# The small steps of layer 1's table, one to four tiles later in three queues

### What does this kernel compute?

```python
h = relu(layernorm(x));  support = h @ weight0            # layer 0, N=3125 nodes, D=256
x = x + segment_sum(support[src] * edge_weight, dst) + bias0      # 50000 edges
h = relu(layernorm(x));  xt = einsum('ni,rio->rno', h, weight1)   # layer 1, R=8 relations
x = x + relu(segment_sum(xt[edge_type, dst], src) + bias1)
```

### What does the change do?

Steps of `table_part` are put later in their queues; no instruction is added or removed, and all waits stay as they are.

| Step | Tile before | Tile after |
|---|---|---|
| `rstd`, VectorE | 8 | 10 |
| `shift`, VectorE | 9 | 11 |
| `h_ring`, ScalarE | 9 | 10 |
| transposes, TensorE | 12 | 13 |
| `hT_hi`, ScalarE | 14 | 15 |
| `hT_lo`, VectorE | 15 | 19 |
| half products, TensorE | 17 to 24 | 18 to 25 |
| copies to `stage1`, ScalarE | 20 to 26 | 21 to 27 |
| TAIL | 27 | 28 |

```diff
-    TAIL = 27
+    TAIL = 28
...
-                    if t == READY[k] + 9:
+                    if t == READY[k] + 10:
                         _, (off,) = nc.values_load_multi_w_load_instructions(
...
-                    if t == READY[k] + 14:
+                    if t == READY[k] + 15:
                         act.wait_ge(s_tp[1], k + 1)
...
-                        if t == READY[k] + 20 + 2 * g:
+                        if t == READY[k] + 21 + 2 * g:
...
-                    if t == READY[k] + LAG + 4:
+                    if t == READY[k] + LAG + 6:
                         dve.wait_ge(s_std[1], k + 1)
...
-                    if t == READY[k] + LAG + 5:
+                    if t == READY[k] + LAG + 7:
                         dve.wait_ge(s_recip, k + 1)
...
-                    if t == READY[k] + 15:
+                    if t == READY[k] + 19:
                         dve.wait_ge(s_hT[1], k + 1)
...
-                    if t == READY[k] + 12:
+                    if t == READY[k] + 13:
                         pe.wait_ge(s_h[1], k + 1)
...
-                    half = t - READY[k] - 17
+                    half = t - READY[k] - 18
```

### Where does the old version spend its time?

The page is one execution under the profiler, slowest core; times in us unless marked ns, Lnnn a source line. Parts: engine busy times, 40 slices in busy tenths (PEclk is TensorE's granted clock), DMA queues, the critical chain, the costliest instruction groups (busy, mean ns, idle before and its releaser), DMA issues.

```text
span 1353.0 us, 25033 instructions
## 1 busy us (share of the span) xinstructions
PE 1026.3 (76%) x5291; PEld 738.2 (55%) x5291; DVE 1017.9 (75%) x3498; ACT 772.1 (57%) x2116; POOL 916.5 (68%) x919
## 2 busy tenths in 40 slices
PE   2588767778778857889899999677777667677766
PEld 2477656656566735667677777444444433333433
DVE  8899769999898898778687765777777765555554
ACT  4899948889788446767677753676766500000000
POOL 1587847777777677666566540777777777777775
PEclk9799979999999979999999999899999987877786
DMA  4011123333333654455556584333333334444442
GB/s 140 2 26 34 30 77 102 101 99 100 105 101 103 90 158 132 148 174 157 156 152 188 152 144 139 100 104 104 105 106 105 105 108 118 116 121 117 116 121 87
DMA packets 83474, 150.16 MB, mean 111 GB/s; under 512 B 18262, under 2 KB 56756, under 8 KB 83380
## 3 DMA queue, kind: packets, MB, share of 16 engines
q0 software_dynamic: 42336, 109.27, 31.1%
q1 hardware_dynamic: 41044, 39.77, 8.8%
HBM read 115.90 MB, written 32.99 MB: 110 GB/s over the span
## 4 chain that ended last, share of the span: by engine, by line
PE 31%; DVE 20%; issue 12%; POOL 11%; ACT 11%; DMA 10%; DVEq 3%; ACTq 0%; POOLq 0%; SPq 0%
POOL rows L428 11%; PE bank L1250 10%; DMA rows<-table,idx 8%; ACT oh_f L468 8%; PE bank L1269 8%; PE bank L1402 7%; PE bank L1241 5%; DVE x_sb L884 4%; DVE oh_m L869 3%; DVE oh_t L819 3%; DVE oh_p L809 2%; DVEq L876 1%; DMA x_sb<-in_x_dram 1%; DVE scan L637 1%; DVE oh_m L872 1%
## 5 line engine op out<-in xcount | busy, mean ns | idle before, releaser
L412 POOL DMA_INDIRECT rows<-table,idx_ring x440 | 437.2, 994 | 197.6 <-issue 118.3
L428 POOL DMA_INDIRECT rows<-table,idx x392 | 374.6, 956 | 163.3 <-issue 99.7
L1269 PE MATMUL bank<-rows,oh_m 128*128 x880 | 331.7, 480 | 138.9 <-DMA rows<-table,idx 64.5
L1250 PE MATMUL bank<-rows,oh_m 128*128 128x256 f32 x880 | 282.9, 407 | 113.1 <-DVE x_sb L884 111.7
L884 DVE TENSOR_TENSOR x_sb<-x_sb,bank 128x256 f32 x880 | 362.9, 412 | 7.4 <-PE bank L1269 5.2
L1241 PE MATMUL bank<-oh_t,oh_f 125*128 125x220 bf16 x2425 | 345.3, 261 | 13.8 <-ACT oh_f L468 10.0
L468 ACT ACTIVATE oh_f<-oh_p,ew_part 125x128 bf16<-125x128 f16 x850 | 324.8, 689 | 28.5 <-DVE oh_p L809 25.6
L1241 PEld LDWEIGHTS bank<-oh_t,oh_f 125*128 125x128 f16 (+1 forms) x2425 | 261.1, 118 | 100.4 <-ACT oh_f L468 16.4
L468 ACT ACTIVATE oh_f<-oh_p,hi 125x128 f16<-125x128 f16 x400 | 269.9, 675 | 79.6 <-DVE oh_p L809 79.5
L1269 PEld LDWEIGHTS bank<-rows,oh_m 128*128 128x128 f32 x880 | 159.0, 218 | 268.7 <-issue 260.9
L468 ACT ACTIVATE oh_f<-oh_p,lo 125x128 f16<-125x128 f16 x400 | 271.3, 678 | 0.0
(11 more groups left out here) (220 smaller groups left out, 750.1 us busy)
## 6 DMA issues: line engine op xcount, KB each, us to landing
table<-stage SPq DMA_DIRECT2D x100, 256.0 KB, 2.4
rows<-table,idx_ring POOLq DMA_INDIRECT x440, 2.9
rows<-table,idx POOLq DMA_INDIRECT x392, 2.8
table<-stage SPq DMA_DIRECT2D x25, 128.0 KB
x_sb<-in_x_dram SPq DMA_DIRECT2D x1, 3072.0 KB
out_dram<-done_first SPq DMA_DIRECT2D x20, 128.0 KB
w_sb<-in_L_gnn_weight_dram SPq DMA_DIRECT2D x2, 1024.0 KB, 15.6
scattered<-pay,place POOLq DMA_INDIRECT x75
```

Source lines behind the costliest of these rows:

```text
L412: pool.indirect_dma_start(out=rows[:, u, :], out_offset=None, in_=table0[:, :], in_offset=bass.IndirectOffsetOnAxis(ap=idx_ring[:, u:u + 1 ...
L428: pool.indirect_dma_start(out=rows1[:, g % RR, :], out_offset=None, in_=table1[:, :], in_offset=bass.IndirectOffsetOnAxis(ap=idx[s % 2][:, ...
L1250: TE.matmul(message_bank(u), oh_m[:, u % OR, :], rows[:, u, :], start=True, stop=True).then_inc(s_msg, 1)
L1269: TE.matmul(message_bank(u), oh_m[:, u % OR, :], rows1_flat[:, ds(slot, D)], start=True, stop=True).then_inc(s_msg, 1)
```

### How fast was the old version?

| Step | Engine, line | Tile | Waits for |
|---|---|---|---|
| `bn_stats`, `bn_aggr` | VectorE L1077, L1080 | 4, 5 | the block's last accumulation |
| square root | ScalarE L546 | 6 | `bn_aggr` |
| `rstd` = reciprocal | VectorE L1083 | 8 | square root |
| `shift` | VectorE L1086 | 9 | `rstd` |
| `h_ring` = relu(x * rstd + shift) | ScalarE L556 | 9 | `shift` |
| two transposes into bank 1 | TensorE L1391 | 12 | `h_ring`, the block before's `hT_lo` |
| `hT_hi`, copy of the bank | ScalarE L562 | 14 | transposes |
| `hT_lo`, bank minus `hT_hi` | VectorE L1092 | 15 | `hT_hi` |
| eight half products of three matmuls | TensorE L1402 | 17 to 24 | `hT_lo` |
| four copies to `stage1` | ScalarE L569 | 20, 22, 24, 26 | its two half products |
| four stores to the table | SyncE L372 | - | its copy |

### Did it help?

Run time went down by 2.5%.

The changed kernel takes 1322.28 us (median of four runs, 1322.15 to 1323.35) against 1356.01 us of the kernel before on the same chip (median of four runs, 1352.87 to 1359.52). The ratio is 0.9753, with an interval of 0.9731 to 0.9774: 33.7 us less. The profiled execution took 1323.35 us, its span 1321.6 us, 31.4 us less than the 1353.0 us of before.

What follows compares the result with a forecast made beforehand. VectorE, standing for ScalarE before `hT_lo` and `rstd`, was taken to starve TensorE in phase 1. From 1354.8 us, less 27.6 (waits) and 2.5 (clock), plus 1.5 (tail) and 4.0 (heavier pairs), gave 1330 us; range 1323 to 1346.

Steps and rivals of the forecast that it cites:

- What is removed: Phase 1: VectorE's waits before `hT_lo` and `rstd` nearly all end, giving TensorE 27.6 us of idle back; bounds nothing and 27.6.
- The clock: TensorE's granted clock falls to 0.66 in three 5 us stretches, 5.1 us lost; 2.5 us taken as coming back.
- Heavier pairs of tiles: VectorE, phase 1: `hT_lo` falls beside the next block's `rstd` and `shift`, so TensorE idles; 4.0 us added, bounds 0 to 17.
- The product behind `hT_lo`: TensorE's first product, tile 18, might wait for `hT_lo` behind VectorE's tile 19; 0 in the fed state.
- The tail: End of phase 1: block 22's `hT_lo` follows VectorE's last accumulations and TensorE waits; 1.5 us added, bounds 0 and 3.
- The other moved steps: `h_ring`, transposes, `hT_hi`, products, copies, `shift`, stores and TAIL: distances kept or time to spare; all at nothing.
- The sum: Whole kernel: 1354.8 - 27.6 - 2.5 + 1.5 + 4.0 = 1330.2 us, forecast as 1330 us; chance 0.73.
- The first: ScalarE, phase 1: `hT_hi` falls further behind at the faster pace, half the waits come back; 1342.5 us, chance 0.11.
- The third: Phase 1: TensorE's idle comes from VectorE's bursts, not its waits, so only the tail counts; 1356 us, chance 0.06.
- The fourth: GpSimd, phase 1: gathers become the limit, slowed to 1.5 us each, 18 us given back; 1348 us, chance 0.03.
- The second: TensorE's products wait for `hT_lo` instead, 1.4 us in each of 24 blocks, 34 us; 1363 us, chance 0.07.

### Why was the prediction right in its mechanism, and which step failed?

*What is removed* (27.6 us of TensorE's idle). Right. Waits before `hT_lo` were to fall under 6 us and fell to 1.2; those before `rstd` were to end and did; TensorE's were to fall under 9 us and fell to 6.7. That the wait before `hT_lo` carries nearly all of it, as 51.2 against 9.7 us suggested, did not hold: alone, its move gave 20.4 us, and the rest came only with `rstd`.

*The clock* (-2.5 us, bounds 0 and 5.1). This is the step that failed, as the mis-sized term of the sum: it stands for all that TensorE's busy time can give back, and the busy time fell by 8.2 us, beyond the term's upper bound. The low stretches are all gone, where half was taken; the matmuls that start in them take 10.1 us from start to start, and as many of the same kinds take 5.5 us in the changed kernel; that is 4.6 us, near the upper bound. The Trainium skill ("TensorE: Matmul & The Clock Gate", section "HAM oscillation") has a stream without gaps keep its clock; by that rule all of it comes back, and the trace agrees with a granted clock of 1.00 over the whole stretch. It does not decide it, as ten waits are left there, and the kernel with `hT_lo` at 20 has no low stretch either, with 23 waits. The other 3.6 us had no term at all: *What is removed* took the idle time of the view of waits for all that a wait costs, and each of the 13 waits that are gone had 0.24 us more, 3.1 us in all. The last 0.5 us stay open.

*Heavier pairs of tiles* (+4.0, bounds 0 and 17). TensorE has 6.7 us of waits left, where the prediction left 3.6 + 4.0 = 7.6 us. The total held, in part by luck, as what is left is not what was foretold: the two longest waits, 1.49 and 1.43 us, follow the sort's steps, not pairs of tiles.

*The product behind `hT_lo`* (0 in the fed state): one wait of 0.4 us. Right, with no tile to spare: the working left 2.6 - 1.8 = 0.8 us, less than a tile, and at tile 20 the products wait 16 times, 10.3 us.

*The tail* (+1.5): +1.2 us, with the 1.12 us wait at the place that was named. *The other moved steps* (nothing): with `hT_lo` one tile behind `hT_hi` and all else moved, the time is that of before; what they give together with the others was not run alone.

*The sum.* Against the forecast's 24.6 us the profiles give 31.4: 5.7 more from the busy time, 1.8 more from the idle time, 0.3 from the tail, 1.0 less after the first gather. The medians' 33.7 us hold 2.3 us more, as the profiled execution of before was 1.2 us faster than its median and that of the changed kernel 1.1 us slower. The forecast's own low, with all bounds together, was 1322 us; the range given began at 1323. That the time falls near that low is chance: the idle time gave less than its bound there (25.4 of 27.6 us) and the busy time more (8.2 of 5.1 us).

*The rivals.* The first (ScalarE stays late) fell: its wait would show before `hT_lo`. The third (hidden anyway) fell, as TensorE's idle time went with the waits. The fourth (gathers): a gather takes 183.68 / 186 = 0.99 us, against 0.97 us before, and TensorE has no wait for gathered rows. The Trainium skill ("GPSIMD Engine Reference", section "1. Specifications") calls GpSimd's ways into SBUF shared with VectorE, with contention from some of VectorE's instructions. Whatever a denser VectorE adds to that here is inside these 0.02 us a gather. The second (TensorE waits for `hT_lo`) exists: it sets in one tile further and outweighs the gain two tiles further.

### What carries over to other kernels?

In queues that run in order, a step that waits belongs behind its producer by the producer's lateness and ahead of its consumer by the queue's own depth; here that left one good tile, with 4 us lost a tile before it and 14 us a tile behind it, so sweep the place by single tiles and read which of the two waits is the longer. The waits for one late engine didn't add up here: ending one made the other grow, so move all steps that wait for it together. When idle gaps of TensorE are closed, count with more than the gaps: here a quarter of the span's gain was busy time, from the clock and from matmuls that overlap where they did not.

### What did the runs show of the hardware that was not expected?

The length of one wait doesn't say whether the clock falls. In the kernel before, a wait of 2.65 us at 662 us was followed by no low stretch (mean 1.00 from 662 to 667 us), and one of 1.97 us at 606 us by one. In the kernel with `hT_lo` alone moved, a wait of 2.33 us at 549 us was followed by no low stretch, and the clock's mean from 520 to 802.1 us is 1.00; with `hT_lo` at 18 the clock fell right behind a wait of 1.27 us, with two others of 1.43 and 0.42 us in the 10 us ahead of it. These are the rows of the latter, timeline and then clock by stretch:

```profile
654.05 0.67 PE L1250 MATMUL bank<-rows,oh_m 128*128 128x256 f32 x2 [1.43 <-DVE x_sb L884]
...
661.54 0.50 PE L1402 MATMUL bank<-w_hi,hT_hi 128*128 128x512 f32 x1 [0.42 <-DVE hT_lo L1092]
...
663.78 0.95 PE L1250 MATMUL bank<-rows,oh_m 128*128 128x256 f32 x2 [1.27 <-DVE x_sb L884]
```

```profile
658.00:663.00 5.00, 4.08 (x21) 2.78 (x19) 2.23 (x9) 4.27 (x13) 3.52 (x5) 1.00 0.50 141
663.00:668.00 5.00, 4.22 (x14) 3.12 (x15) 3.62 (x15) 4.18 (x12) 3.63 (x4) 0.66 0.66 200
```

The message at 663.78 us takes 0.95 us in place of 0.67. What it is that the clock answers to was not settled here. A wait of TensorE costs about 0.24 us beside its own length, by the rows above; 0.17 us of it lie ahead of the wait, in the last matmul before it.
